# Covered waits, filler matmuls and a new issue order in a small attention and expert kernel

**Trace summary.** One profiled execution on the slowest core, in us unless ns is written; L12 is line 12 of the kernel. 1 busy time (PEld: TensorE's weight loads), 2 busy tenths in 40 slices (PEclk: granted clock), 3 DMA queues, 4 the chain that ended last, 5 costly groups with the idle time before them and its releaser, 6 DMA issues.

```text
span 80.3 us, 1476 instructions
## 1 busy us (share of the span) xinstructions
PE 69.7 (87%) x508; PEld 41.3 (51%) x513; DVE 48.5 (60%) x159; ACT 41.1 (51%) x74; POOL 17.5 (22%) x35
## 2 busy tenths in 40 slices
PE   4999999899799998996899999999989979999300
PEld 1477886555756764653557637344455335544100
DVE  1004906981986696542869525898418692699680
ACT  1420680097033162753533645998978999646000
POOL 7370301640040004000030400004400029006600
PEclk9999999999999999999999999999999999999995
DMA  0899300000000000000000000000000000000101
GB/s 21 221 255 311 130 0 0 0 0 0 8 0 0 4 0 0 0 0 8 0 0 0 0 8 0 4 0 0 0 0 0 0 8 0 0 0 0 65 0 65
DMA packets 2166, 2.23 MB, mean 28 GB/s; under 512 B 368, under 2 KB 1648, under 8 KB 2160
## 3 DMA queue, kind: packets, MB, share of 16 engines
q1 hardware_dynamic: 1872, 1.95, 8.1%
q10 hardware_dynamic: 288, 0.20, 0.8%
HBM read 1.88 MB, written 0.26 MB: 27 GB/s over the span
## 4 chain that ended last, share of the span: by engine, by line
PE 59%; DVE 19%; issue 8%; ACT 6%; POOL 2%; POOLq 2%; DVEq 0%
PE s_banks L652 8%; PE bank L752 6%; PE bank L744 5%; PE st_banks L654 5%; DVE nm_pad L438 5%; PE bank L669 4%; ACT p2t L331 4%; PE bank L593 4%; PE bank L757 3%; PE bank L602 3%; DVE xn L422 3%; PE s_banks L706 3%; DVE ye L507 3%; PE st_banks L584 2%; PE bank L706 2%
## 5 line engine op out<-in xcount | busy, mean ns | idle before, releaser
L438 DVE TENSOR_REDUCE nm_pad<-s_banks 128x4 f32<-128x1024 f32 x8 | 9.8, 1226 | 5.9 <-PE s_banks L652 5.9
L331 ACT ACTIVATE p2t<-st_banks 128x1024 f32<-128x1024 f32 x8 | 8.2, 1025 | 6.9 <-PE st_banks L654 6.9
L263 POOL TENSOR_SCALAR var_eps<-mv 128x2 f32<-128x2 f32 x8 | 1.8, 222 | 39.4 <-DVE mv L415 39.4
L652 PE MATMUL s_banks<-k,q 32*128 32x256 f32 x64 | 9.1, 399 | 1.4 <-DVE nm_pad L438 1.2
L706 PE MATMUL s_banks<-xs,w 64*128 64x512 f32 x22 | 9.4, 636 | 0.0
L654 PE MATMUL st_banks<-q2n,k 32*128 32x256 f32 x64 | 9.1, 399 | 0.1
L752 PE MATMUL bank<-warm 128*128 128x512 bf16 x26 | 8.7, 390 | 0.2 <-issue 0.2
L744 PE MATMUL bank<-hid,w 128*64 128x256 f32 x64 | 8.5, 391 | 0.0
L317 ACT COPY xs<-bank 128x256 f32<-128x256 f32 x8 | 3.0, 373 | 9.7 <-PE bank L602 9.7
L652 PEld LDWEIGHTS s_banks<-k,q 32*128 32x128 f32 x64 | 5.8, 184 | 3.3 <-issue 2.6
L349 ACT ACTIVATE hid<-s_banks,vec 128x512 f32<-128x512 f32 x11 | 7.4, 691 | 0.0
(11 more groups left out here) (105 smaller groups left out, 125.4 us busy)
## 6 DMA issues: line engine op xcount, KB each, us to landing
w<-in_w SPq DMA_DIRECT2D x2, 256.0 KB, 5.0
xp<-in_xp SPq DMA_DIRECT2D x2, 128.0 KB, 2.8
xt<-in_xt SPq DMA_DIRECT2D x1, 256.0 KB, 3.8
sel<-in_sel SPq DMA_DIRECT2D x1, 256.0 KB, 4.7
out<-res SPq DMA_DIRECT2D x2, 128.0 KB, 1.7
rowv<-in_rowv SPq DMA_DIRECT2D x1, 129.0 KB, 3.0
wqk<-in_wqk ACTq DMA_DIRECT2D x1, 128.0 KB, 2.8
wa<-in_w_attn SPq DMA_DIRECT2D x1, 100.0 KB, 4.5
```

Of the source, the lines that this page charges most:

```text
L331: nc.scalar.activation(p2t[:, hp, b % PRING], st_banks[:], ACT.Exp, scale=DH ** -0.5).then_inc(p2t_ready[hp], 1)
L438: nc.vector.tensor_reduce(nm, s_banks[:], AX_X, ALU.max, negate=True).then_inc(nmax2_ready[hp], 1)
L652: last_s = nc.tensor.matmul(s_banks[:, h, t, :], q2[head(hp, h), b, rows(t)], k2[head(hp, h), b, :], start=True, stop=True, tile_position= ...
```

**Old kernel.**

| | before |
|---|---|
| median of 3 runs | 81.67 us (81.41 to 82.01) |
| the profiled execution's own time | 82.07 us |
| its span in the profile | 80.3 us |
| PE (TensorE matmul) busy | 69.7 us, 87% |
| PEld (TensorE weight load) busy | 41.3 us, 51% |
| DVE (VectorE) busy | 48.5 us, 60% |
| ACT (ScalarE) busy | 41.1 us, 51% |
| POOL (GpSimd) busy | 17.5 us, 22% |
| filler matmuls by `heat` (L752) | 26 recorded matmuls, 31 weight loads |

**Task.**

```python
# x: (4, 64, 16, 16); n = 256 pixels
q, k, v = (einsum('oc,bcn->bon', W, xf) + b  for W, b in first weights)
scores = softmax(einsum('bci,bcj->bij', q, k))
x = gamma * einsum('bcj,bij->bci', v, scores) + x
t = tokens(x)                                     # (4, 256, 64)
u = layernorm(t)
q, k, v = heads(u @ W.T + b)                      # 4 heads of 16
t = t + softmax(q @ k.T / 4) @ v
u = layernorm(t)
probs = softmax(u @ gate_w + gate_b)              # 8 experts
cw = probs kept at its two largest, 0 elsewhere
t = t + sum_e cw[:, e] * (gelu(u @ W1[e] + b1[e]) @ W2[e] + b2[e])
return t as (4, 64, 16, 16)
```

**Patch.** Three things change. First, each engine keeps a table of the semaphore values that it has already waited for, and leaves out a wait that an earlier one covers (`fresh`); where a step has several waits, their order is also changed, so that the data it needs is mostly waited for last. The waits inside `link` stay. Second, all 31 `heat:0` are gone from TensorE's order; the six at the start stay. Third, the order of the steps on all four engines is another one, worked out with the time of TensorE's weight loads left out. The operations themselves are the same.

```diff
+SKIP_KNOWN = True
 ORDER = {
     "tensor": """
-        heat:0 qk:0 v1:0 logits:0 qk:1 v1:1 heat:0 probs:0 heat:0 heat:0 probs:1 heat:0 values:0 heat:0 heat:0
-        heat:0 heat:0 values:1 logits:1 heat:0 xn0:0 heat:0 heat:0 projv:0 proj:0 heat:0 probs:2 xn0:1 heat:0
-        cross:0 values:2 heat:0 cross:1 proj:1 probs:3 heat:0 shift:0 cross:2 xn0:2 heat:0 heat:0 heat:0
-        values:3 cross:3 proj:2 projv:1 heat:0 heat:0 heat:0 shift:1 cross:4 xn0:3 heat:0 heat:0 proj:3 projv:2
-        cross:5 mix:0 cross:6 attend:0 heat:0 shift:2 heat:0 mix:1 cross:7 heat:0 attend:1 projv:3 cross:8
-        heat:0 shift:3 heat:0 heat:0 xn1:0 cross:9 heat:0 xn1:1 mix:2 glogits:0 cross:10 up:0 mix:3 attend:2
-        up:1 attend:3 gweights:0 up:2 spread:0 ystart:0 xn1:2 up:3 xn1:3 down:0 spread:1 glogits:1 up:4 down:1
-        up:5 down:2 gweights:1 up:6 spread:2 down:3 down:4 down:5 spread:3 up:7 down:6 down:7 ystart:1""",
+        qk:0 v1:0 logits:0 v1:1 qk:1 probs:0 probs:1 values:0 logits:1 values:1 probs:2 xn0:0 proj:0 values:2
+        cross:0 xn0:1 probs:3 projv:0 cross:1 proj:1 values:3 cross:2 xn0:2 shift:0 proj:2 cross:3 projv:1
+        cross:4 xn0:3 shift:1 proj:3 cross:5 mix:0 shift:2 cross:6 attend:0 projv:2 cross:7 mix:1 cross:8
+        shift:3 attend:1 xn1:0 cross:9 mix:2 cross:10 xn1:1 attend:2 glogits:0 projv:3 up:0 mix:3 up:1 attend:3
+        gweights:0 up:2 spread:0 xn1:2 up:3 down:0 xn1:3 spread:1 glogits:1 up:4 down:1 down:2 up:5 ystart:0
+        gweights:1 up:6 spread:2 down:3 down:4 down:5 spread:3 up:7 down:6 down:7 ystart:1""",
...
     "gpsimd": """
-        fill:0 gamma:0 selround:0 stat0:0 b2split:0 stat0:1 stat0:2 stat0:3 stat1:0 stat1:1 stat1:2 stat1:3
+        gamma:0 stat0:0 stat0:1 b2split:0 stat0:2 stat0:3 fill:0 selround:0 stat1:0 stat1:1 stat1:2 stat1:3
         ysum:0 ysum:1""",
...
+def unseen():
+    seen = {}
+    def fresh(sem_, value):
+        new = not SKIP_KNOWN or seen.get(sem_.name, 0) < value
+        seen[sem_.name] = max(value, seen.get(sem_.name, 0))
+        return new
+    return fresh
...
             def take(bank, sem_, value):
-                if bank in released:
+                if bank in released and fresh(*released[bank]):
                     pe.wait_ge(*released[bank])
                 released[bank] = (sem_, value)
...
             def values(b):
-                pe.wait_ge(p1t_copied, b + 1)
-                pe.wait_ge(v1_ready, b // 2 + 1)
+                if fresh(v1_ready, b // 2 + 1):
+                    pe.wait_ge(v1_ready, b // 2 + 1)
                 take("misc", t1_ready, 2 * b + 2)
+                if fresh(p1t_copied, b + 1):
+                    pe.wait_ge(p1t_copied, b + 1)
```

More of the change, by code:

```diff
@@ new lines @@
+    "scalar": """
+        q1:0 expo:0 expo:1 probs:0 q1:1 probs:1 expo:2 probs:2 xn0:0 expo:3 k2:0 q2:0 xn0:1 probs:3 q2:1 k2:1
+        xn0:2 k2:2 q2:2 softmax0:0 xn0:3 softmax1:0 k2:3 softmax0:1 q2:3 ocopy:0 softmax1:1 softmax0:2 ocopy:1
+        softmax1:2 xn1:0 softmax0:3 ocopy:2 xn1:1 softmax1:3 gshift:0 up:0 up:1 ocopy:3 up:2 gweights:0 up:3
+        up:4 cwb:0 up:5 cwb:1 xn1:2 up:6 up:7 xn1:3 cwb:2 cwb:3 up:8 gshift:1 up:9 up:10 gweights:1 up:11 cwb:4
+        up:12 up:13 cwb:5 cwb:6 cwb:7 up:14 up:15""",
@@ new lines @@
+    "vector": """
+        k1:0 v1:0 logits:0 logits:1 v1:1 k1:1 values:0 stat0:0 aggr0:0 logits:2 values:1 xn0:0 stat0:1 logits:3
+        aggr0:1 xn0:1 values:2 stat0:2 scores0:0 v2:0 aggr0:2 scores1:0 xn0:2 values:3 stat0:3 aggr0:3 scores0:1
+        shift:0 xn0:3 scores1:1 v2:1 scores0:2 shift:1 scores1:2 shift:2 scores0:3 attend:0 t2:0 stat1:0 v2:2
+        aggr1:0 scores1:3 xn1:0 shift:3 attend:1 t2:1 stat1:1 aggr1:1 xn1:1 attend:2 gshift:0 t2:2 v2:3 gpick:0
+        stat1:2 aggr1:2 attend:3 gweights:0 t2:3 xn1:2 stat1:3 aggr1:3 xn1:3 scale:0 gshift:1 gpick:1 scale:1
+        gweights:1 scale:2 scale:3 scale:4 scale:5 ybase:0 scale:6 yend:0 scale:7 ybase:1 yend:1""",
@@ L238, in gamma @@
             def gamma(_):
-                pool.wait_ge(in_vec, 16)
-                pool.wait_ge(in_wv, 16)
+                if fresh(in_vec, 16):
+                    pool.wait_ge(in_vec, 16)
+                if fresh(in_wv, 16):
+                    pool.wait_ge(in_wv, 16)
                 nc.gpsimd.tensor_scalar(wv1g[:], wv1[:], vec[:, V_GAMMA:V_GAMMA + 1], None, ALU.mult).then_inc(gamma_w, 1)
-                pool.wait_ge(in_rowv, 16)
+                if fresh(in_rowv, 16):
+                    pool.wait_ge(in_rowv, 16)
                 rv = rowv[:, B_V1:B_V2].rearrange("p (s c) -> p s c", s=2)
@@ L260, in stat @@
                 if ln == 0 and b == 0:
[L261 to L262 removed]
+                    if fresh(half_set, 1):
+                        pool.wait_ge(half_set, 1)
+                if fresh(var_ready[ln], b + 1):
+                    pool.wait_ge(var_ready[ln], b + 1)
                 nc.gpsimd.tensor_scalar(var_eps[:, ln, b, :], mv[:, ln, b, :, 1], LN_EPS, None, ALU.add).then_inc(eps_added[ln], 1)
[L264 removed]
+                if fresh(eps_added[ln], b + 1):
+                    pool.wait_ge(eps_added[ln], b + 1)
                 nc.gpsimd.tensor_tensor(rstd[:, ln, b, :], var_eps[:, ln, b, :], minus_half[:], ALU.pow).then_inc(rstd_ready[ln], 1)
             def b2split(_):
[L269 removed]
+                if fresh(in_b2, 16):
+                    pool.wait_ge(in_b2, 16)
                 nc.gpsimd.tensor_copy(b2_hi[:], b2[:]).then_inc(b2_rounded, 1)
[L271 removed]
+                if fresh(b2_rounded, 1):
+                    pool.wait_ge(b2_rounded, 1)
                 nc.gpsimd.tensor_tensor(b2_lo[:], b2[:], b2_hi[:], ALU.subtract).then_inc(b2_split, 1)
             def ysum_add(hf):
[L276 removed]
+                if fresh(ye_ready, hf * (EP + 1) + 2):
+                    pool.wait_ge(ye_ready, hf * (EP + 1) + 2)
                 nc.gpsimd.tensor_tensor(ysum[:, hf, 0], ye[:, hf, 0], ye[:, hf, 1], ALU.add).then_inc(ysum_ready, 1)
[L278 to L279 removed]
+                if fresh(ysum_ready, 2 * hf + 1):
+                    pool.wait_ge(ysum_ready, 2 * hf + 1)
+                if fresh(ye_ready, hf * (EP + 1) + 3):
+                    pool.wait_ge(ye_ready, hf * (EP + 1) + 3)
                 nc.gpsimd.tensor_tensor(ysum[:, hf, 1], ysum[:, hf, 0], ye[:, hf, 2], ALU.add).then_inc(ysum_ready, 1)
@@ L290, in _ @@
             nc.scalar.preload_act_table(ACT.Exp)
-            act.wait_ge(in_vec, 16)
+            if fresh(in_vec, 16):
+                act.wait_ge(in_vec, 16)
             def col(v, n=P):
@@ L296, in q1_out @@
             def q1_out(p):
-                act.wait_ge(q1_mm, p + 1)
+                if fresh(q1_mm, p + 1):
+                    act.wait_ge(q1_mm, p + 1)
                 nc.scalar.activation(q1[:, p, :], bank_q[:, 0:N], ACT.Identity, bias=col(V_BQ)).then_inc(q1_ready, 1)
             def expo(b):
-                act.wait_ge(nmax1_ready, b + 1)
                 if b >= PRING:
-                    act.wait_ge(p1t_ready, b - PRING + 1)
+                    if fresh(p1t_ready, b - PRING + 1):
+                        act.wait_ge(p1t_ready, b - PRING + 1)
+                if fresh(nmax1_ready, b + 1):
+                    act.wait_ge(nmax1_ready, b + 1)
                 for t in range(T):
@@ L331, in softmax @@
+                if fresh(st_ready[hp], b + 1):
+                    act.wait_ge(st_ready[hp], b + 1)
                 nc.scalar.activation(p2t[:, hp, b % PRING], st_banks[:], ACT.Exp, scale=DH ** -0.5).then_inc(p2t_ready[hp], 1)
             def ocopy(b):
-                act.wait_ge(o2_ready, b + 1)
+                if fresh(o2_ready, b + 1):
+                    act.wait_ge(o2_ready, b + 1)
                 nc.scalar.copy(o2[:, b, :], bank_o[:, 0:N]).then_inc(o2_copied, 1)
             def gshift(hf):
-                act.wait_ge(gate_shifted, hf + 1)
+                if fresh(gate_shifted, hf + 1):
+                    act.wait_ge(gate_shifted, hf + 1)
@@ L366, in _ @@
         def _(dve):
+            fresh = unseen()
             done = [0]
@@ L386, in logits @@
             def logits(b):
-                dve.wait_ge(s1_mm, b // 2 + 1)
+                if fresh(s1_mm, b // 2 + 1):
+                    dve.wait_ge(s1_mm, b // 2 + 1)
                 nc.vector.tensor_reduce(nmax1[:, b, :], s_banks[:, b % 2], AX_X, ALU.max, negate=True).then_inc(nmax1_ready, 1)
             def values(b):
-                dve.wait_ge(pv1_ready, b + 1)
+                if fresh(pv1_ready, b + 1):
+                    dve.wait_ge(pv1_ready, b + 1)
                 if b == 0:
-                    dve.wait_ge(in_xt, 16)
+                    if fresh(in_xt, 16):
+                        dve.wait_ge(in_xt, 16)
                 pv = bank_misc[:, 0:T * CV].rearrange("p (t c) -> p t c", t=T)
@@ L403, in stat @@
                 if ln == 0:
-                    dve.wait_ge(t1_ready, 2 * b + 2)
-                else:
-                    dve.wait_ge(t2_ready, b + 1)
+                    if fresh(t1_ready, 2 * b + 2):
```

(107 more changed lines are left out.)

132 lines of the change are left out of this document (81 added, 51 removed).

**After the run.** Change in run time: -4.1%.

The changed kernel took 78.55 us, the median of 4 executions, against 81.81 us for the kernel before on the same chip. The ratio is 0.9594 with a 95% interval of 0.9535 to 0.9652, some 3.3 us or 4% faster.

A forecast was written before the change was run, and what follows sets the result against it. Up to 47 us TensorE's order was taken as the bound, after that TensorE and ScalarE were both full. The sum was 81.67 - 2.2 (fillers) - 0.4 (waits) + 1.2 (order) = 80.3 us, range 78.2 to 83.2 us.

The forecast's parts named there:

- the third term: Where the new order, made without TensorE's weight loads (busy 6.28 and 6.68 of 10 us), doesn't hide them: 1.2 us cost.
- The fillers, forecast at 2.2 us: Up to 47 us, removing 31 fillers returns a little under half their chain time, as other engines become the limit: 2.2 us.
- the 5.0 us of their chain share: The filler line's 6% of the chain of waits over the 80.3 us span: about 5.0 us.
- The waits, forecast at 0.4 us: Waits left out shorten issue by some 0.4 us in all, an estimate, as most were long met.
- The way to the other side: At 10 to 20 us emptier TensorE loses clock: 5 us at half, about 83.5 us; chance slower by over 1% 0.22.

**Why the prediction was wrong.**

The forecast was 80.3 us, 1.4 us faster, as 2.2 us from the fillers plus 0.4 us from the waits less 1.2 us for the new order. The kernel gained 3.3 us. The direction was right. The step that failed is the third term, a cost of 1.2 us for the new order because it was made without regard to TensorE's weight loads: with the fillers gone the new order saved 1.8 to 2.2 us. With it failed the adding up, which took each part to be worth the same beside the others.

**Main cause.** The new issue order and the removal of the fillers gain together what neither gains alone. Four kernels show it, all with the waits of the change. The ratio is that to the kernel before (0.9868 rests on two executions), and the time in brackets is the start of the last result in the profiled execution:

| | order of before | new order |
|---|---|---|
| with 31 fillers | 0.9927 (77.16 us) | 1.0136 (77.93 us) |
| without | 0.9868 (76.13 us) | 0.9594 (74.06 us) |

By the ratios the new order costs 2.1% (1.7 us) with fillers and gains 2.7% (2.2 us) without them. The fillers' removal gains 0.6% (0.5 us, not clear of the noise) in the old order and 5.4% (4.4 us) in the new. The single traces agree in sign but not in size, as their starts differ: the first maximum of the first attention began at 8.16 and 7.02 us in the row with fillers, and at 7.37 and 7.11 us in the row without. Counted from there to the last result, the order costs 1.91 us with fillers and gains 1.81 us without them. The kernel before took 69.71 us for this stretch and the changed one 66.95 us. Of these 2.76 us, 0.71 are the waits and 2.05 the pair of order and fillers, and the other 0.91 of the 3.67 us between the two traces were there at the first maximum.

**The order, forecast at +1.2 us, was worth -1.8 to -2.2 us once the fillers were gone.** The argument was that TensorE's weight loads, 6.3 to 6.7 us busy in 10, would show where the order ignored them. They did not: between 10 and 20 us weight loads were busy 6.54 of 10 us after as well, and the matmuls behind them ran at the same pace (eight records of scores in 1.06 to 1.13 us before, 1.06 us after). What the order did was not looked at: it starts the first attention's scores of the second image pair before the second image's attention output (their first maximum on VectorE at 12.48 instead of 15.69 us) and aggregates the fourth image's statistics ahead of a 1.23 us reduction, so that the normalised fourth image starts at 25.37 instead of 31.44 us. Both can be read in the orders of TensorE and VectorE in the whole diff. Had the order been priced first, with the fillers in place, 1.2 us of cost would have been near the 1.7 to 1.9 us measured, but by luck, as no slower matmul shows there either, and the miss would then lie in the fillers.

**The fillers, forecast at 2.2 us, were worth 0.2 to 1.0 us in the old order and 3.9 to 4.4 us in the new.** To take only part of the 5.0 us of their chain share was right in kind, but a filler's price isn't a property of the filler. In the old order, work of VectorE and ScalarE ends the waits almost as late as the fillers did: the second reduction of the second attention's scores begins 2.46 us after the first with or without fillers, right behind VectorE's earlier steps, and TensorE's next step waits for it. In the new order TensorE's real steps follow each other directly where the fillers stood, and three fillers in front of the fourth image's output cost 0.75 us of the path. The loss with fillers adds up along the kernel, to 2.09 us by the fourth of these reductions, 3.16 by the eighth and 3.87 at the end.

**The waits, forecast at 0.4 us, were worth 0.6 us** with the old order (ratio 0.9927) and about 0.9% with the new (0.9687 with the old waits, 0.9594 with the new). Part of it is a shorter stretch of issue behind the operation that was waited for, 0.14 us in place of 0.46 us ahead of one set of attention scores, where the wait that ends last now stands last. How much came from leaving waits out and how much from reordering them was not tried.

**The way to the other side, a clock that falls without fillers, was real, but its reason and its price were off.** It was given 83.5 us for 5 us at half clock, which no sum of the forecast yields: added to 80.3 us they give 82.8 us if 5 us of time pass at half clock, and 85.3 us if 5 us of work do. The reason given was that TensorE would be a third emptier between 10 and 20 us; its busy time there fell only from 9.56 to 8.75 of 10 us. Where a trace shows the fall, it lasts longer than that: at a clock of 0.50 for about 10 us from 47 us on in the kernel with only its fillers removed, and for 20 us from 21 us on in a kernel without fillers that had the new waits and the new order in its later part only. In the changed kernel one execution of four took 90.94 us at a mean clock of 0.806, and with the fillers removed alone all four took 85.5 to 99.46 us, at 0.922 down to 0.724. The median of the change was not moved by it, but the mean of its four executions, (78.48 + 78.62 + 78.22 + 90.94) / 4 = 81.6 us, is within 0.2 us of that of the kernel before (81.8 us).

**What to carry to other kernels.**

When a change removes work and reorders the rest, its terms don't add: price the removal in the new order, and ask what ends the chain once it is gone. Read a new order by which long serial strand it starts earlier, and by whether the steps behind are placed to use that, not by which engine's busy share its author ignored. When two traces are compared, look first how far apart they already are at the first common step. Before fillers are taken out, look at every execution and not at the median: what they may buy is a shorter slow tail.

**What the hardware did that was not expected.**

Without fillers the clock fell to 0.50 although TensorE never stood idle for long. In the kernel with only the fillers removed, the longest gap between recorded matmuls ahead of the fall at about 47 us was the 0.86 us in brackets in TensorE's timeline here, and TensorE was busy 7.92 of the 10 us from 36 to 46 us:

```profile
10.77 0.94 PE L593 MATMUL bank<-v,p1t 128*128 128x65 f32 x7
12.58 0.63 PE L593 MATMUL bank<-v,p1t 128*128 128x65 f32 x4 [0.86 <-DVE t L398]
```

At 0.50 eight f32 records of scores took 2.01 us instead of the 1.08 to 1.13 us they take at 1.00. The executions with a mean clock under 0.97 were 0 of the 35 on record with the old order and its fillers (26 of the kernel before, 9 with the waits alone), 6 of 8 with the old order without them, 2 of 8 with them in the new order, and 8 of 18 in the four kernels with the new order or a part of it and no fillers. In the old order it is the missing fillers that lower the clock; in the new one they didn't secure it. Which property of the work decides it was not isolated. The Trainium skill, page "TensorE: Matmul & The Clock Gate", section "HAM oscillation — how this bites in real kernels", puts a fall of the clock down to long idle gaps, by which this kernel would have kept it; the measurement decides, and gaps under 0.9 us did not protect it. Its next section, "A second HAM failure mode: psum-queue depth-cycling", also tells of a clock that oscillates in a kernel whose TensorE idles briefly and often. The trace here is nearer to that, with gaps of 0.86 us and less, but while TensorE was at work it shows one fall and one rise.

The start differs as well, and the granted clock doesn't show it: it reads 1.00 from the first microsecond in all traces, yet the second projection of the first image pair took 1.06 us in the kernel before and 0.59 us in the changed one (starts at 4.99 and 4.54 us):

```profile
4.99 1.06 PE L555 MATMUL bank<-xp,wqk 128*128 128x256 f32 x2
```

```profile
4.54 0.59 PE L632 MATMUL bank<-xp,wqk 128*128 128x256 f32 x2
```

The two run at different pace before any difference in order beyond one filler. Two kernels that don't differ at all up to there on TensorE show the same. Both have the 31 fillers and start with the new order; the first has the new order throughout, the second only up to the fourth image's transposes:

```profile
4.50 0.59 PE L633 MATMUL bank<-xp,wqk 128*128 128x256 f32 x2
```

```profile
4.99 1.06 PE L633 MATMUL bank<-xp,wqk 128*128 128x256 f32 x2
```

Their first maximum begins at 7.02 and 8.06 us. So 1.04 us between two single traces can come from the start alone. The Trainium skill, page "TensorE: Matmul & The Clock Gate", section "Part 1: The HAM clock gate (the "warmup" mystery)", says that the moment at which matmuls speed up varies from run to run; these traces agree. The first maximum lay between 6.95 and 7.79 us in all six kernels without fillers and between 8.02 and 8.16 us in three of the four with them, so that one filler ahead of it may have a part in it; that was not settled.
